# A graph layer's row gathers: each group waits for the landing of the group before

### What is the reference?

```python
m_in = jnp.concatenate([x[src], x[dst], edge_attr], axis=-1)   # 64 + 64 + 16
h = jax.nn.silu(m_in @ W1 + b1)
messages = jax.nn.silu(h @ W2 + b2)
agg = jax.ops.segment_sum(messages, dst, num_segments=x.shape[0])
node_in = jnp.concatenate([x, agg], axis=-1)
out = _layernorm(x + jax.nn.silu(node_in @ W3 + b3), axis=-1)
```

### What was edited?

In the loop over the groups from 12 on, GpSimd waits, ahead of the wait for the free slot, until all gathered rows of the group before have landed. The first 12 groups and the last one of 5 tiles are as they were.

```diff
             with pool.If(general == 0):
                 def refill(k, v, tiles):
 
+                    pool.wait_ge(s_xg[(v - 1) % S], rows_landed(k, v - 1))
                     pool.wait_ge(s_in_T, done(k, v - S))
                     pool.nop(nofuse=True)
                     fill(k, v, tiles)
```

### What did one profiled run look like?

One profiled execution on the slowest core, in us unless ns is written; L12 is line 12 of the kernel. 1 busy time (PEld: TensorE's weight loads), 2 busy tenths in 40 slices (PEclk: granted clock), 3 DMA queues, 4 the chain that ended last, 5 costly groups with the idle time before them and its releaser, 6 DMA issues.

```text
span 3503.0 us, 55765 instructions
## 1 busy us (share of the span) xinstructions
PE 3337.9 (95%) x19180; PEld 2572.3 (73%) x19180; DVE 2787.3 (80%) x4834; ACT 1059.2 (30%) x1714; POOL 2625.6 (75%) x2785
## 2 busy tenths in 40 slices
PE   4999999999999999999999999999999999999996
PEld 3777777777777777777777777777777777777774
DVE  5788888888888788878878787788877888787786
ACT  3322233322323232232322323223232322323223
POOL 7777777777777777777777777777777777777775
PEclk9999999999999999999999999999999999999998
DMA  7112121221222122222221222122121221222211
GB/s 178 35 36 47 36 42 35 44 40 35 49 36 42 36 42 42 36 42 42 38 40 35 47 38 42 35 35 49 35 42 35 42 42 36 42 42 38 39 29 30
DMA packets 323693, 149.52 MB, mean 43 GB/s; under 512 B 213054, under 2 KB 278623, under 8 KB 323414
## 3 DMA queue, kind: packets, MB, share of 16 engines
q0 software_dynamic: 88800, 91.11, 14.9%
q1 hardware_dynamic: 232774, 54.48, 7.3%
q10 hardware_dynamic: 1840, 0.34, 0.1%
HBM read 136.09 MB, written 9.62 MB: 42 GB/s over the span
## 4 chain that ended last, share of the span: by engine, by line
PE 32%; POOL 23%; issue 8%; DVE 4%; DMA 2%; DVEq 0%; ACT 0%; POOLq 0%; ACTq 0%
POOL edge_in L519 23%; PE pick_ps L1117 20%; PE in_ps L1055 5%; PE z_ps L1078 4%; PE z_ps L1072 2%; DMA edge_in<-in_x_dram,src_i 2%; PE agg_ps L1100 1%; DVE edge_in L797 1%; DVE rows_T L864 1%; DVE z_ps L811 0%; DVE z_ps L827 0%; DVE pair L831 0%; DVE every L822 0%; DVE kept L880 0%; DVE sums L842 0%
## 5 line engine op out<-in xcount | busy, mean ns | idle before, releaser
L519 POOL DMA_INDIRECT edge_in<-in_x_dram,src_i x2775 | 2624.4, 946 | 847.5 <-issue 820.1
L1117 PE MATMUL pick_ps<-parts,rows_T 128*128 128x512 f32 (+1 forms) x9100 | 2140.8, 389 | 21.4 <-DVE kept L880 11.6
L1117 PEld LDWEIGHTS pick_ps<-parts,rows_T 128*128 128x128 f32 x9100 | 1627.9, 188 | 387.2 <-issue 20.2
L618 ACT ACTIVATE z_ps<-z_ps,zero_col 128x512 f32<-128x512 f32 x391 | 258.8, 662 | 2206.4 <-DVE z_ps L811 2206.4
L811 DVE TENSOR_TENSOR z_ps<-z_ps,b_rep 128x512 f32<-128x512 f32 x391 | 273.2, 699 | 542.1 <-PE z_ps L1078 541.9
L1055 PEld LDWEIGHTS in_ps<-ident,edge_in 128*128 128x128 f32 x3128 | 338.0, 142 | 406.6 <-issue 314.5
L1055 PE MATMUL in_ps<-ident,edge_in 128*128 128x128 f32 x3128 | 426.6, 280 | 80.9 <-DMA edge_in<-in_x_dram,src_i 53.0
L610 ACT COPY in_T<-in_ps 128x1024 f32<-128x1024 f32 x391 | 396.2, 1013 | 154.5 <-PE in_ps L1055 152.9
L1078 PEld LDWEIGHTS z_ps<-w_bd,h_T 128*128 128x128 f32 x3128 | 409.5, 192 | 42.3 <-DVE pair L834 11.1
L1078 PE MATMUL z_ps<-w_bd,h_T 128*128 128x128 f32 x3128 | 417.5, 277 | 9.0 <-DVE pair L834 9.0
L1072 PE MATMUL z_ps<-in_T,w_in 128*64 128x512 f32 x782 | 407.9, 603 | 1.2 <-ACT in_T L610 1.2
(11 more groups left out here) (104 smaller groups left out, 1117.8 us busy)
## 6 DMA issues: line engine op xcount, KB each, us to landing
edge_in<-in_x_dram,src_i POOLq DMA_INDIRECT x2775
ea<-in_edge_attr_dram SPq DMA_DIRECT2D x48, 512.0 KB, 4.5
w_in<-node_terms SPq DMA_DIRECT2D x391, 12.0 KB
node_terms<-h_T SPq DMA_DIRECT2D x12, 256.0 KB, 2.4
node_terms<-lot_T SPq DMA_DIRECT2D x12, 256.0 KB, 2.5
y<-in_x_dram SPq DMA_DIRECT2D x15, 192.0 KB, 2.9
term<-node_terms SPq DMA_DIRECT2D x15, 192.0 KB, 3.3
out_dram<-y SPq DMA_DIRECT2D x15, 192.0 KB
```

Source lines behind the costliest of these rows:

```text
L519: pool.indirect_dma_start(out=edge_in[:, to_slot, t, XS], out_offset=None, in_=x[:, :], in_offset=bass.IndirectOffsetOnAxis(ap=indices[:, ...
L1117: last = nc.tensor.matmul(pick_ps[at % PICK_BANKS][:, 0:(b - a) * H], rows_T[:, n % ROW_SETS, c, :], parts[:, j, a:b, :].rearrange("p k f ...
```

### How long did it take before?

| | before |
|---|---|
| time, median of 3 runs (lowest to highest) | 3505.47 us (3504.03 to 3505.66) |
| the profiled execution: time, span in its trace | 3504.89 us, 3503.0 us |
| TensorE (PE) busy | 3337.9 us, 95% |
| VectorE (DVE) busy | 2787.3 us, 80% |
| GpSimd (POOL) busy, nearly all of it gathers (L519) | 2625.6 us, 75% |
| ScalarE (ACT) busy | 1059.2 us, 30% |
| mean granted TensorE clock | 0.993 of full speed |

### What was predicted before the run?

The prediction took GpSimd's back-to-back gathers to bound the kernel, with TensorE close behind at 95%. 378 groups x 1.55 us of longer gap = 586 us; 3505 + 586 = 4091 us, forecast as 4090 us, range 3960 to 4240.

### Did it help?

New time over old: 1.232, so slower.

The kernel with the wait takes 4318.22 us (median of 8 runs, 4312.51 to 4323.54) against 3505.01 us (8 runs of the kernel before); the ratio is 1.232, 95% interval 1.2306 to 1.2333. It is slower by 813 us, and the time lies above the range of 3960 to 4240 us.

What follows compares the result with a forecast made beforehand.

Steps and rivals of the forecast that it cites:

- GpSimd sets the pace: GpSimd's gathers: busy 2624.4 us plus 847.5 us idle ahead of them, together 3471.9 us of a 3503.0 us span.
- nothing gives its lost time back: GpSimd's chain of gathers: all 586 us of added gaps lie on the path.
- 1.5 to 1.6 us of each landing lie uncovered: End of each group: rows land 2.40 to 2.56 us after the last gather's start; the gather itself takes 0.94.
- the next gather can start only after it with something like the present 0.30 us of issue behind it: Border between groups: after the landing comes the usual issue time, so the gap grows from 0.30 to about 1.85 us.
- 586: Predicted loss in us at the borders of groups 12 to 389: 378 waits of 1.55 us each.
- about 4200 us for a wait that adds 0.3 us of its own: GpSimd's new wait: if it adds its own 0.3 us per group, the time is about 4200 us.
- TensorE adds nothing: TensorE: some 8.6 us of work per group in 10.3 us, so no added time unless its clock falls in the pauses.
- The forecast's way to no loss: GpSimd's new wait: the landing is already there when the next group's first gather is ready; 3505 us, within 0.2% chance 0.02.

### Why was the prediction wrong?

The main cause of the loss: GpSimd's gathers run back to back in the kernel before and set its pace, and the wait puts a gap in front of each of 378 groups in which GpSimd does nothing. These gaps are 2.45 us long on the mean where 0.305 us stood; 378 times the difference is 809 us, and the time rose by 813 us. With the wait set one group further back, so that it is always met in time, the kernel took 3503.6 us; with the wait behind the first gather of the group, so that this gather runs while the rows of the group before land, it took 3751.1 us.

- That GpSimd sets the pace, and that nothing gives its lost time back, was right. The idle time ahead of its gathers rose by 809.4 us and the span by 806.8 us.
- That 1.5 to 1.6 us of each landing lie uncovered was right. The rows of a group's last gather land 2.4 us after its start (median), of which the gather itself is busy for 0.94 us; that leaves 1.5 us.
- The step that failed is "the next gather can start only after it with something like the present 0.30 us of issue behind it". From the landing to the next gather 0.78 us pass in the common case, nearly all of them (0.72 us) behind the end of the wait. The 0.30 us of before may be what is left to see when GpSimd's next gather is made ready behind a running one; no run tests that. The 0.48 us that were missing, times 378, are 181 us: 3505 + 586 + 181 = 4272 us.
- A second part wasn't foreseen at all. 52 of the 378 gaps are some 0.9 us longer than the others (3.1 to 3.4 us in place of about 2.3), about 48 us in all: 4320 us, where 4318 us were measured. Nothing in the kernel before shows them, where no gap between two gathers is longer than 0.32 us.
- The forecast did give about 4200 us for a wait that adds 0.3 us of its own, but held this for an edge of the range. It took the time between two gathers that need not wait for the price of starting one that had to.
- That TensorE adds nothing was right, although its granted clock fell from 0.993 to 0.941: with half of its picking matmuls left out, which drops 621 us of its busy time and its clock to 0.817, the kernel took 4315.4 us, the same as with all of them.
- The forecast's way to no loss, that the landing is there already and the time stays at 3505 us, needs a wait one group further back; there it is what happens (3503.6 us).

How much of the restart belongs to the waits that stand behind the new wait was tried by putting the landing wait last: 4278.1 us, 40 us less, 0.11 us per group. Of these 0.11 us only 0.04 are the restart, which fell from 0.79 to 0.75 us; most of the others are a landing of 2.37 us in place of 2.45, which the kernel with half of the picking matmuls shows too, with the waits in the order of the change. So some 0.44 us of the restart per group remain without a cause that a run here shows. A nop stood behind the wait in every run; it costs nothing behind a wait that is met in time, but no run leaves it out behind one that blocks. The 52 long gaps have no known cause either: they stay in the same groups when the landing wait stands last (49 of 52) and when TensorE has half of its picking to do (50 of 52), and all but one are gone when the wait stands behind the group's first gather.

### What carries over to other kernels?

Where an engine issues transfers back to back and its time fills the span, expect a wait for the landing of its own last transfer to cost the whole uncovered latency, plus a restart that can be longer than the gap between two transfers that don't wait; here it was 1.5 + 0.78 us in place of 0.30 us, in every group. Look for the restart price in a row where the engine did block, and don't take it from rows where it ran freely. If such a wait is needed, set it one group further back, where that older landing is enough, or behind some of the next transfers: one gather of 1.25 us ahead of the wait bought back 567 of 813 us.

### What did the runs show of the hardware?

- A gather of 128 rows of 256 bytes keeps GpSimd busy for 0.94 us, the next follows 0.30 us later, and its rows land 2.4 us after its start (median; 2.3 to 3.4 in the kernel with the wait). The Trainium skill, "DMA: Bandwidth & Descriptors", section "Anatomy of one DMA — SWDGE (gpsimd) path", gives a fixed cost of about 2.0 us and 436 bytes per ns; for 32 KB that makes an estimate of 2.08 us, and the measured 2.4 us decide.
- Behind a wait that blocked, 0.72 us pass from the end of the wait to the start of the next gather, in the change as it is, with half of the picking matmuls, and with the wait behind the first gather. In the long gaps it is some 0.9 us more. These come mostly at a distance of 5 or 10 groups (groups 25, 30, 40, 50, 55, 65), with all of TensorE's work and with half of its picking matmuls, so TensorE isn't their cause; with the wait behind the first gather they are gone, in all but one of the 52 groups. What causes them stays open.
- TensorE's mean granted clock was lower in the kernels in which it waited more for rows: 0.993 before (53.0 us of waiting for rows), 0.941 with the wait (695.7 us), and 0.817 with half of the picking matmuls too (1291.2 us). The picking matmuls took 389, 409 and 500 ns on the mean. None of it reached the time, since in the two kernels with the lower clock TensorE waited for rows.
